# A vision transformer with a state-space layer and experts: the attention exponentials turned by a product with the identity in place of the transpose mode

## The chip, the cores and the metric

The kernel runs on one core of a Trainium2 chip. The metric is the device time of one execution in microseconds (us); lower is better. Engines: TensorE (PE in the profile, its weight loads PEld), VectorE (DVE), ScalarE (ACT), GpSimd (POOL), and SyncE (SP), which issues most transfers.

## The reference, cut to what matters

128 images are cut into 196 patches each; with a class token that makes T = 197 tokens of 128 features. Two transformer blocks with 8 heads of 16 features follow, then a two-way state-space (Mamba) layer, a layer norm, and a routed mixture of 64 experts. The part that the change touches is the attention of the two blocks, all in float32:

```python
q, k, v = jnp.moveaxis(qkv, 2, 0)
scale = 1.0 / float(np.sqrt(D_HEAD))
attn = jnp.einsum('bthd,bshd->bhts', q, k) * scale
attn = jax.nn.softmax(attn, axis=-1)
out = jnp.einsum('bhts,bshd->bthd', attn, v).reshape(Bx, Tx, C)
```

## The kernel before

The kernel takes two images at a time, which makes 64 steps. A step carries three things at once: block 0 of the transformer for image pair i + 2 (called r = 0), block 1 for pair i + 1 (r = 1), and the state-space layer for pair i. Each engine has one instruction stream, laid down by `loop`: it goes through the list `STAGES` (the transformer's stages of both blocks, interleaved by hand) and after each stage puts those units of the state-space layer (`UNITS`) that the table `PLACE` gives to that place of that engine. So the order within an engine is fixed, and an instruction that waits holds back all behind it on its engine.

The attention of one block goes in ROUNDS = 8 rounds, n = 0 to 7: a round is one half of the 197 queries (99 rows, `CT`) and two of the eight heads. For each round, block r and image b of the pair there are two stages. They share one PSUM bank, psS[2 * r + b], so there are four such chains (r and b each 0 or 1), and in each of them a round must have left the bank before the next one enters:

- `score`: TensorE multiplies queries and masked keys, 99 x 394 (L1029); VectorE takes the minimum over each head's 197 columns (L759); ScalarE writes the exponentials to P (L588, one instruction for each of two heads).
- `turn`: TensorE turns the two 99 x 197 blocks of P, in four pieces of 99 x 99, into the same PSUM bank (L1036); ScalarE copies the bank, 99 x 396, to PTs (L594). The next round's `score` of that bank waits for the copy.

TensorE's `turn` waits on p_ready, which ScalarE raises after the second exponential; its last piece raises round_done, on which ScalarE's copy waits. After each half of the rounds `value` multiplies the turned exponentials with V (L1047). In a step there are 32 turns (2 blocks, 8 rounds, 2 images), which is 128 pieces, and over 64 steps 2048 turns and 8192 pieces.

Between those stages TensorE's stream holds the state-space layer's sums (`sum_`, L1119), its projections (L1092, L1103, L1111), the merge with HB and YS (L1135 to L1137), and the transformer's dense products (L1003, L1008, L1013 to L1018, L1053 to L1079). VectorE's holds the scans (L843) and the products around them (L834, L848, L852), ScalarE's the decays (L664). After the 64 steps a loop over pairs of experts runs (L1166 to L1176), and a final layer norm.

Of the kernel before, what the change touches and what calls it, by code (L numbers as in the profile page):

```python
# [24 lines left out]
CT = 99  # L25
# [93 lines left out]
def vit_mamba_moe(nc, patches, weights, vectors, consts, bcsel_d, gate_b, w13, w2, out):  # L119
# [12 lines left out]
    with ctx:  # L132
        def sb(name, shape, dt=f32):
            return ctx.enter_context(nc.sbuf_tensor(name, shape, dt))
# [17 lines left out]
        def c(name, a=0, b=None):  # L152
            at, n = C_COLS[name]
            return cst[:, at + a:at + (n if b is None else b)]
# [20 lines left out]
        P = sb("P", [CT, 2, G, 2, TP])  # L175
# [60 lines left out]
        psS = ctx.enter_context(nc.psum_tensor("psS", [128, 4, 512], f32))  # L236
# [757 lines left out]
        def _(pe):  # L994
            mm = nc.tensor.matmul
# [35 lines left out]
            def turn(i, r, n, b):  # L1031
                pe.wait_ge(p_ready[r], i * ROUNDS * 4 + n * 4 + b + 1)
                for m in range(2):
                    for k in range(NQ):
                        at = (m * NQ + k) * CT
                        last = nc.tensor.transpose(psS[0:CT, 2 * r + b, at:at + CT], P[:, r, b, m, k * CT:(k + 1) * CT], c("ident")[0:CT, 0:CT])  # L1036
                last.then_inc(round_done[r], 1)

            def value(i, r, q):
# [100 lines left out]
            def route(i):  # L1140
# [9 lines left out]
                for q in range(NC4 + 1):  # L1150
                    for p in range(min(q + 1, NC4)):
                        last = mm(psB[0:CT, q * E:(q + 1) * E], (before_h if p == q else ones_h)[0:CT, 0:CT], selh[:, p, :], start=p == 0, stop=p == min(q, NC4 - 1))
                last.then_inc(pos_done, 1)

            loop(pe, "pe", {"conv": conv, "norm": norm, "qkv": qkv, "score": score, "turn": turn, "value": value, "den": den, "wo": wo,
                      "gate": gate, "up": up, "down": down},
                 {"project": project, "xproj": xproj, "dtproj": dtproj, "sum": sum_, "merge": merge, "leave": leave,
# [3 lines left out]
            with pe.Fori(0, E // 4) as e:  # L1161
                for b in range(2):
                    p = 2 * e + b
                    pe.wait_ge(gathered[b], e * 64 + 64)
                    for k in range(4):
                        last = nc.tensor.transpose(psS[:, 0, k * D:(k + 1) * D], ex[b][:, k, 0:D], c("ident"))  # L1166
# [3 lines left out]
                    for h in range(2):  # L1170
                        for k in range(2):
                            last = mm(psS[0:MD, 1 + k, h * CAP:(h + 1) * CAP], ew[b][:, h, k * MD:(k + 1) * MD], exT[:, h * CAP:(h + 1) * CAP], start=True, stop=True)  # L1172
                    last.then_inc(e13_done, 1)
                    pe.wait_ge(e_gated, p * 3 + 3)
                    for k in range(4):
                        last = mm(psS[:, 3, k * D:(k + 1) * D], ea[:, k * 128:(k + 1) * 128], ew[b][0:MD, k // 2, D:2 * D], start=True, stop=True)  # L1176
# [97 lines left out]
```

## Time and profile before

| | us |
|---|---|
| median of 3 runs | 10079.41 |
| lowest and highest | 10078.43, 10083.74 |
| the profiled execution | 10094.31 |
| its span, first to last instruction | 10092.0 |
| TensorE matmul busy | 7383.3 |
| VectorE busy | 7626.3 |
| ScalarE busy | 5955.2 |
| mean granted TensorE clock | 0.84 |

The rows below come from the profiled execution, which is 15 us over the median. The clock is a share of full speed, 2.4 GHz; TensorE has two levels here, 1.00 and 0.50. Matmuls overlap each other in the engine, so that the length of one record is more than what it adds; what one adds is read from where records start.

### The profile page before, as it was taken

The numbers are of one execution on the slowest core, as the hardware profiler recorded it, in microseconds if no ns is written. First come the engines' busy times: TensorE is split into PE (matmuls) and PEld (weight loads), VectorE is DVE, ScalarE is ACT, GpSimd is POOL, SyncE is SP. The second block draws the span as 40 slices with busy tenths as digits, with TensorE's granted clock in tenths as the row PEclk, the third lists the DMA queues.
The fourth block names the chain that finished last, engine by engine and source line by source line (L and its number), as shares of the span: only waits on it lengthen the run. The fifth ranks groups of instructions, "written<-read, shape, count | busy, mean of one in ns | idle before, by whom it ended". The sixth has DMA issues, their size and how long they took to land. (4 is left out here: it accounts for less than half of the span.)

```text
span 10092.0 us, 133690 instructions
## 1 busy us (share of the span) xinstructions
PE 7383.3 (73%) x40708; PEld 4223.1 (42%) x40708; DVE 7626.3 (76%) x10135; ACT 5955.2 (59%) x12843; POOL 893.7 (9%) x657
## 2 busy tenths in 40 slices
PE   6767777777777777777777777777777777777441
PEld 3444444444444444444444444444444444444221
DVE  3877878778877887778777877788778777887525
ACT  5565655666666666666666666666666666665211
POOL 0242423200000000000000000000000000000273
PEclk9888888888888888888888888888888888888655
DMA  3222322222322232223222322222222222222334
GB/s 128 99 88 89 105 82 101 96 99 98 109 102 93 98 109 106 92 95 114 104 89 95 114 104 96 94 109 104 96 97 106 104 96 102 101 110 96 86 61 126
DMA packets 284018, 1007.89 MB, mean 100 GB/s; under 512 B 45448, under 2 KB 135404, under 8 KB 275052
## 3 DMA queue, kind: packets, MB, share of 16 engines
q1 hardware_dynamic: 248556, 981.23, 26.9%
q0 software_dynamic: 34816, 21.19, 1.5%
q14 instruction: 625, 5.12, 0.2%
q8 instruction: 21, 0.34, 0.0%
HBM read 938.66 MB, written 63.58 MB: 99 GB/s over the span
## 5 line engine op out<-in xcount | busy, mean ns | idle before, releaser
L1036 PE MATMUL psS<-cst,P 99*99 99x99 f32 x8192 | 1211.6, 299 | 1100.7 <-ACT P L588 1081.1
L1029 PE MATMUL psS<-KM,Q 128*99 128x394 f32 x4096 | 1912.9, 608 | 133.8 <-ACT PTs L594 131.4
L588 ACT ACTIVATE P<-psS,least_s 99x197 f32<-99x197 f32 x4096 | 1424.3, 429 | 809.6 <-DVE least_s L759 794.7
L843 DVE TENSOR_TENSOR_SCAN hs<-dA,hs 128x1576 f32<-128x1576 f32 x512 | 1762.0, 3441 | 62.3
L1036 PEld LDWEIGHTS psS<-cst,P 99*99 99x99 f32 x8192 | 1036.8, 203 | 1642.3 <-ACT P L588 1473.8
L759 DVE TENSOR_REDUCE least_s<-psS 99x2 f32<-99x394 f32 x2048 | 1102.2, 562 | 682.6 <-PE psS L1029 646.4
L664 ACT ACTIVATE dA<-dt_,aneg 128x394 f32<-128x394 f32 x2048 | 1191.4, 635 | 39.3 <-DVE hs L843 39.3
L1029 PEld LDWEIGHTS psS<-KM,Q 128*99 128x99 f32 x4096 | 757.0, 205 | 943.4 <-issue 533.5
L594 ACT ACTIVATE PTs<-psS 99x396 f32<-99x396 f32 x2048 | 994.6, 520 | 238.4 <-PE psS L1036 238.3
L568 ACT ACTIVATE sq<-X 128x394 f32<-128x394 f32 x320 | 169.4, 530 | 1405.0 <-DVE X L788 759.7
L1119 PE MATMUL psY<-hs,cst 128*128 128x394 f32 x2048 | 882.1, 558 | 68.8 <-DVE hs L852 67.9
L848 DVE TENSOR_TENSOR hs<-hs,cr 128x1576 f32<-128x1576 f32 x512 | 917.8, 1793 | 0.0
L834 DVE TENSOR_TENSOR hs<-hs,u 128x1576 f32<-128x1576 f32 x512 | 916.5, 1790 | 0.0
L1066 PE MATMUL psS<-Hn,wts 128*115 128x394 f32 x1024 | 592.0, 721 | 304.5 <-DVE PTs L777 300.2
L484 POOL COPY HB<-H 128x394 f32<-128x394 f32 x64 | 32.9, 514 | 8450.0 <-PE psY L1137 8257.4
L1119 PEld LDWEIGHTS psY<-hs,cst 128*128 128x128 f32 x2048 | 405.3, 212 | 378.8 <-DVE hs L852 126.3
L582 ACT ACTIVATE KM<-psG,cst 128x396 f32<-128x396 f32 x1024 | 557.7, 613 | 0.0
L490 POOL DMA_INDIRECT slot_scratch<-toki,sloti x320 | 523.9, 1637 | 368.9 <-DVEq L946 266.8
L1066 PEld LDWEIGHTS psS<-Hn,wts 128*115 128x115 f32 x1024 | 262.2, 264 | 591.2 <-DVE PTs L777 355.9
L852 DVE TENSOR_TENSOR hs<-hs 128x788 f32<-128x788 f32 x512 | 492.0, 961 | 2.2
L1047 PE MATMUL psG<-PTs,V 99*32 99x99 f32 x16384 | 397.3, 251 | 58.8 <-ACT PTs L594 58.8
L1008 PE MATMUL psS<-sq,cst 128*128 128x394 f32 x640 | 289.0, 534 | 200.6 <-ACT sq L568 200.6
(186 smaller groups left out, 9798.3 us busy)
## 6 DMA issues: line engine op xcount, KB each, us to landing
hs<-bc_scratch SPq DMA_DIRECT2D x512, 788.0 KB, 4.2
cr<-bc_scratch SPq DMA_DIRECT2D x512, 788.0 KB, 5.6
pat<-patches SPq DMA_DIRECT2D x64, 1176.0 KB, 6.1
rows_scratch<-zeros SPq DMA_DIRECT2D x1, 19104.0 KB, 62.4
hs<-sum_scratch SPq DMA_DIRECT2D x24, 512.0 KB, 3.5
out<-hs SPq DMA_DIRECT2D x24, 512.0 KB, 2.6
sum_scratch<-HW SPq DMA_DIRECT2D x64, 148.5 KB
bc_scratch<-dtbc SPq DMA_DIRECT2D x128, 49.2 KB, 5.9
```

The lines of the kernel that those rows point to most:

```text
L582: last = nc.scalar.activation(KM[:, r, k, :, :].rearrange("p g t -> p (g t)"), psG[:, r, 0:2 * TP], ACT.Copy, scale=c("heads", k, k + 1))
L588: last = nc.scalar.activation(P[:, r, b, m, 0:T], psS[0:CT, 2 * r + b, m * T:(m + 1) * T], ACT.Exp, bias=least_s[:, r, b, m:m + 1], scale= ...
L594: nc.scalar.activation(PT[:, r, b, 2 * h:2 * h + 2, :, :].rearrange("p h c t -> p (h c t)"), psS[0:CT, 2 * r + b, 0:2 * TP], ACT.Copy).the ...
L664: last = nc.scalar.activation(dA[:, g % 2, k, :], dt_[:, d, :], ACT.Exp, scale=aneg[:, d, n:n + 1])
L759: nc.vector.tensor_reduce(least_s[:, r, b, :], psS[0:CT, 2 * r + b, 0:2 * T].rearrange("p (e t) -> p e t", e=2), axis=AX, op=ALU.min).then ...
L834: nc.vector.tensor_tensor(hs[:, g % HBUF, :, :], hs[:, g % HBUF, :, :], u[:, d, :].unsqueeze(1).to_broadcast([128, QN, N]), ALU.mult).then ...
L843: nc.vector.tensor_tensor_scan(h, dA[:, g % 2, :, :].rearrange("p n t -> p (n t)"), h, 0.0, ALU.mult, ALU.add).then_inc(scan_ready, 1)
L848: nc.vector.tensor_tensor(hs[:, g % HBUF, :, :], hs[:, g % HBUF, :, :], cr[:, g % CBUF, :, :], ALU.mult).then_inc(mul_done, 1)
L1029: mm(psS[0:CT, 2 * r + b, 0:2 * T].rearrange("p (e t) -> p e t", e=2), Q[:, r, b, q * CT:(q + 1) * CT], KM[:, r, 2 * h:2 * h + 2, b, 0:T], ...
L1036: last = nc.tensor.transpose(psS[0:CT, 2 * r + b, at:at + CT], P[:, r, b, m, k * CT:(k + 1) * CT], c("ident")[0:CT, 0:CT])
L1066: last = mm(to.rearrange("p (g t) -> p g t", g=G), w(f"{name}{r}", f * FW, (f + 1) * FW), Hn[:, r, :, 0:T], start=True, stop=True)
L1119: last = mm(psY[:, 0:N], c("ident"), hs[:, g % HBUF, k, :], start=q == 0 and k == 0, stop=False)
```

## The change

The four pieces of a turn are made by an ordinary matrix product, P as the stationary and the identity as the moving operand, in place of the instruction's transpose mode. Operands, destination, order, waits and semaphores stay as they were. `mm` is `nc.tensor.matmul`.

```diff
@@ -1033,7 +1033,7 @@
                 for m in range(2):
                     for k in range(NQ):
                         at = (m * NQ + k) * CT
-                        last = nc.tensor.transpose(psS[0:CT, 2 * r + b, at:at + CT], P[:, r, b, m, k * CT:(k + 1) * CT], c("ident")[0:CT, 0:CT])
+                        last = mm(psS[0:CT, 2 * r + b, at:at + CT], P[:, r, b, m, k * CT:(k + 1) * CT], c("ident")[0:CT, 0:CT], start=True, stop=True)
                 last.then_inc(round_done[r], 1)
```

## Rows read from the trace of the kernel before

**Rows 1.** The page: busy time of the engines, and 40 slices of the span.
```profile
PE 7383.3 (73%) x40708; PEld 4223.1 (42%) x40708; DVE 7626.3 (76%) x10135; ACT 5955.2 (59%) x12843; POOL 893.7 (9%) x657
...
PE   6767777777777777777777777777777777777441
...
DVE  3877878778877887778777877788778777887525
ACT  5565655666666666666666666666666666665211
...
PEclk9888888888888888888888888888888888888655
```

**Rows 2.** Groups of instructions by line, of PE: the last xN counts records.
```profile
L1029 PE MATMUL psS<-KM,Q 128*99 128x394 f32 x4096 | 1912.9, 608 | 133.8 <-ACT PTs L594 131.4 <-ACT KM L582 0.9 <-DVE V L755 0.8
L1036 PE MATMUL psS<-cst,P 99*99 99x99 f32 x8192 | 1211.6, 299 | 1100.7 <-ACT P L588 1081.1 <-issue 0.6
...
L1135 PE MATMUL psY<-cst,HB 128*99 128x128 f32 x512 | 97.9, 273 | 0.7 <-DVE YS L856 0.7
...
L1143 PE MATMUL psB<-cst,HW 99*128 99x99 f32 x40 | 6.6, 297 | 4.0 <-issue 4.0
```

**Rows 3.** Timeline of PE in three places: start, length, line, operands, records.
```profile
342.66 0.38 PE L1135 MATMUL psY<-cst,HB 128*99 128x128 f32 x2
342.88 0.38 PE L1136 MATMUL psY<-wts,YS 128*99 128x128 f32 x2
343.10 0.38 PE L1137 MATMUL psY<-wts,YS 128*99 128x128 f32 x2
...
5540.67 0.51 PE L1036 MATMUL psS<-cst,P 99*99 99x99 f32 x4
...
5592.45 2.32 PE L1036 MATMUL psS<-cst,P 99*99 99x99 f32 x12 [3.82 <-ACT P L588]
```

**Rows 4.** Weight loads of the same two kinds (PEld).
```profile
L1036 PEld LDWEIGHTS psS<-cst,P 99*99 99x99 f32 x8192 | 1036.8, 203 | 1642.3 <-ACT P L588 1473.8 <-issue 145.1
L1029 PEld LDWEIGHTS psS<-KM,Q 128*99 128x99 f32 x4096 | 757.0, 205 | 943.4 <-issue 533.5 <-ACT PTs L594 301.1 <-ACT KM L582 106.4
```

**Rows 5.** Waits over the span: waiter, releaser, us in total, times, longest.
```profile
PE psS L1036 <- ACT P L588: 1081.1, 536, 4.7
...
ACT PTs L594 <- PE psS L1036: 238.3, 411, 8.6
```

**Rows 6.** Three whole steps: busy us (records) of PE, PEld, DVE, ACT, POOL, clock, DMA.
```profile
7945.80:8092.40 146.60, 114.58 (x623) 65.85 (x622) 113.64 (x140) 91.48 (x197) 0.52 (x1) 0.84 0.27 99
8379.30:8520.60 141.30, 107.24 (x624) 61.84 (x623) 113.53 (x140) 91.00 (x197) 0.52 (x1) 0.89 0.28 103
5505.30:5648.60 143.30, 111.23 (x623) 63.34 (x622) 113.55 (x140) 91.13 (x197) 0.52 (x1) 0.87 0.28 101
```

**Rows 7.** The stretches ahead of each fall of the clock in the last of these steps.
```profile
5530.30:5533.70 3.40, 1.62 (x15) 1.45 (x16) 3.29 (x7) 3.19 (x10) 0.00 (x0) 1.00 0.21 55
5540.50:5543.90 3.40, 1.39 (x13) 1.06 (x12) 1.05 (x2) 3.40 (x8) 0.00 (x0) 1.00 0.00 0
5550.80:5554.20 3.40, 2.84 (x14) 1.36 (x12) 1.49 (x4) 3.34 (x8) 0.00 (x0) 1.00 0.43 115
5561.00:5564.40 3.40, 0.59 (x4) 0.43 (x4) 3.17 (x5) 1.46 (x4) 0.00 (x0) 1.00 0.89 347
5588.30:5591.70 3.40, 0.32 (x1) 0.00 (x0) 3.40 (x7) 1.81 (x6) 0.00 (x0) 1.00 0.41 169
5619.00:5622.40 3.40, 0.85 (x3) 0.56 (x4) 3.40 (x5) 1.12 (x3) 0.00 (x0) 1.00 0.02 7
5629.30:5632.70 3.40, 0.17 (x1) 0.00 (x0) 3.40 (x4) 1.80 (x3) 0.00 (x0) 1.00 0.68 222
```

**Rows 8.** Of the first three of those stretches, the turns' instructions (L1036) alone.
```profile
5530.30:5533.70 3.40, 1.62 (x15) 1.45 (x16) 1.00 0.21 55
5540.50:5543.90 3.40, 1.22 (x12) 1.06 (x11) 1.00 0.00 0
5550.80:5554.20 3.40, 0.94 (x8) 0.77 (x8) 1.00 0.43 115
```

**Rows 9.** The seven stretches at the low clock that followed these.
```profile
5533.70:5540.50 6.80, 6.16 (x16) 3.07 (x15) 2.58 (x5) 5.35 (x15) 0.00 (x0) 0.50 0.01 3
5543.90:5547.30 3.40, 3.26 (x8) 1.29 (x7) 1.01 (x2) 3.37 (x7) 0.00 (x0) 0.51 0.00 0
5554.20:5557.60 3.40, 3.33 (x9) 1.94 (x9) 3.07 (x6) 3.37 (x9) 0.00 (x0) 0.50 0.88 360
5564.40:5571.20 6.80, 4.77 (x16) 3.35 (x17) 6.66 (x6) 5.08 (x11) 0.00 (x0) 0.50 0.00 0
5591.70:5598.50 6.80, 6.05 (x21) 4.42 (x22) 6.46 (x4) 4.72 (x12) 0.00 (x0) 0.50 0.03 6
5622.40:5625.80 3.40, 3.40 (x7) 1.68 (x6) 3.40 (x3) 2.90 (x5) 0.00 (x0) 0.51 0.01 2
5632.70:5639.50 6.80, 5.44 (x9) 2.72 (x10) 6.46 (x8) 2.36 (x2) 0.00 (x0) 0.50 0.31 126
```

## The prediction, made before the changed kernel ran

> **What bounds the kernel now.** I read the page's busy times and slices first. No engine is full: TensorE's records cover 73% of the span, VectorE's 76%, ScalarE's 59%, and this stays level from the first tenth of the span to the tail [rows 1]. So the kernel is bound by the order of work across engines, and the question is how much of an added instruction comes out at the end. The last line of those slices is the second thing to see: TensorE's granted clock stands at 0.8 to 0.9 through the 64 steps, a mixture of its two levels, so the same instruction has two prices. I then read the groups by line, for the number of records per call, the timeline, for what one record adds at either level, the waits, for who stands behind a turn, and last the stretches of a few steps, for where the clock falls and what that is worth.
>
> **What is removed and added.** Removed: 8192 pieces in transpose mode. They show as 8192 records, one for each, and the 40 other transposes, L1143, show one each as well [rows 2]. Added: 8192 float32 products. A float32 product shows two records: L1135 is called 4 times a step, 256 times in all, and has 512; L1029 is called 32 times a step, 2048 times, and has 4096 [rows 2]. So I expect 16384 records of L1036 and as many weight loads.
>
> The price of a record. A product of 128 columns at the full clock begins 0.22 us before the next, so 0.11 for each of its records; two of them last 0.38, which leaves 0.16 of latency behind the last [rows 3]. A turn's four records last 0.51; less 0.16 that is 0.35, or 0.088 for each. Scaled to 99 columns, the product's record would be 0.11 x 99 / 128 = 0.085. The weight load is no cheaper for the transposes (203 ns beside 205 for L1029, both of 99 columns [rows 4]), and so I take a second record at the price of the first, 0.088. Below this stands 0.085, above it 0.11, if the unscaled price held. At the low clock twelve records last 2.32; less a latency of 0.16 to 0.33, that is 0.17 to 0.18 each [rows 3]; I take 0.17, about twice the other.
>
> The Trainium skill puts it otherwise. Its page TensorE: Matmul & The Clock Gate, section Terms, calls the transpose mode four times faster for FP32, and its page Perfetto Trace Analysis, section Optimizing Tensor Performance, says to make transposes as transposes and not as matmuls. The rows show a factor of two, in records and in time; by a factor of four a piece would gain 0.26 in place of 0.088.
>
> Per step, then. The clock was 0.87 in the plain step from 5505.3 [rows 6], which is 26% of the time at the low level. 128 added records cost 128 x (0.74 x 0.088 + 0.26 x 0.17) = 14.0 us of TensorE's time, in a step of 143.3.
>
> **How much of that passes on.** Behind a turn stand the copy L594 on ScalarE and, in TensorE's own stream, whatever comes next. If the copy is held by something else and TensorE has a pause coming, the 0.35 us (four records) vanish. From below: ScalarE stood idle until the turn's end ahead of 411 of the 2048 copies, which is 0.20 [rows 5]. From above: ahead of 536 of the 2048 turns TensorE stood idle for the exponentials [rows 5]; the other 1512, 0.74, came right behind other work of TensorE, which is then queued and hands a delay on. With neither row nearer, I take the middle, 0.47. The delay then goes to the next score of that bank, VectorE's minimum, the exponentials and the next turn, and, through TensorE's order, to the state-space sums L1119.
>
> **The clock.** In the step from 5505.3 the clock fell seven times. Ahead of the last four falls TensorE was nearly idle (0.17 to 0.85 us busy in 3.4), and of turns there was at most one; the change adds next to nothing there. Ahead of the first three it was busy for 1.62, 1.39 and 2.84 us, of which the turns were 1.62, 1.22 and 0.94 [rows 7, 8]. There were about four, three and two turns, and each gets 0.35 us longer, so those stretches come to 3.0, 2.4 and 3.5 us, all of it in products. I take it that these three falls don't happen. Behind them lay 6.8 + 3.4 + 3.4 = 13.6 of the 37.4 us at the low clock [rows 9].
>
> What is that worth? The step from 7945.8 took 146.6 us at a clock of 0.84, the one from 8379.3 took 141.3 at 0.89, with the same busy time of VectorE and ScalarE within 0.5 us [rows 6]. At the low level they spent 0.32 x 146.6 = 46.9 and 0.22 x 141.3 = 31.1 us. So 15.8 us fewer there went with 5.3 us less of the step, 0.34 for each. The gain is 13.6 x 0.34 = 4.6 us a step. Its bounds: nothing, if turns made as products hold the clock no better than as transposes; and 13.6 x 0.5 = 6.8, if all of the low stretches were TensorE's own time (it was busy for 12.75 of those 13.6 us [rows 9]).
>
> **The sum.** At the new clock (23.8 us low in a step of about 145, 16%) the added records cost 128 x (0.84 x 0.088 + 0.16 x 0.17) = 12.9 us; 0.47 of it is 6.1. Less 4.6 leaves +1.5 us a step, and +96 us over 64 steps. The tail after the steps has no turn. On the profiled execution's 10094 that makes 10190; this execution is 15 over the median, so about 10175, +1.0%. The bounds together: 0.20 x 12.9 - 6.8 = -4.2 a step, 9810; and 0.74 x 14.0 = +10.4 a step with no gain from the clock, 10742.
>
> **The rivals.**
>
> - *The clock comes back further, and the kernel is faster.* The low stretches at 5564.4 and 5591.7 lasted 6.8 us each though TensorE was busy, largely with turns after the wait for exponentials [rows 3, 9]. With products in place of transposes they may end after half of that. Then 20.4 us of low clock go, worth 6.9 a step, against 6.1: -0.8 a step, 10030; with a pass share of 0.20 it would be -4.3, 9800. For it: every turn at the low clock is a queue of TensorE, which is just what keeps the engine occupied. Against it: the scans leave TensorE without any work ahead of four falls, and products don't change that. It decides from 18 us fewer at the low clock, a mean clock in a step of about 0.93. Beside this stands the skill's page TensorE: Matmul & The Clock Gate, section Part 4: PE-mode transpose, by which the full clock does not engage for transposes; the stretch before 5554.2, busy for 2.84 us with 0.94 of turns in it and yet followed by a fall, agrees in part, while the stretch of turns alone, 1.62 of 3.4 us, can't tell it from plain idleness. By that rule the time would be this rival's, 10030.
> - *The clock gives nothing.* A fall comes from the waits for exponentials, and these stay. Then 14.0 x 0.47 = 6.6 a step, 10500, up to 10742 at the upper share. For it: the low stretches with most turns come after a wait of 3.82 us [rows 3], not after turns. Against it: the first three falls.
> - *A product costs four records' time.* Then a piece gains 0.26, 33.8 us a step; 0.47 of it is 15.9, less 4.6 is +11.3 a step, some 10800. Against it: L1135 to L1137. It is the skill's factor above (TensorE: Matmul & The Clock Gate, Terms) taken at its word.
> - *It is hidden, or nothing changes.* The two effects cancel (the cost passes at 0.36), or the product is issued as the same single record. The second is held off by every float32 product of the trace, which has two [rows 2]. 10079.
>
> **How the numbers follow.** A measurement of this kernel can tell about 0.2%, or 20 us, from no change. Chances: the forecast, slower by 0.2% to 3.5%, 0.45; faster through the clock 0.27; the two cancel or nothing changes 0.13; no gain from the clock 0.12; four records' time 0.03. So faster 0.27, within 0.2% 0.13, slower 0.60. The range, 9920 to 10490, leaves out the lower part of the faster case (0.08) and most of the last two (0.12). The likeliest case's own range is 10100 to 10430. Its two terms have opposite signs and nearly the same size, so the sum is poorly known although each step is near a row.
>
> **What the profile after would show.** 16384 records of L1036, some 0.088 us apart at the full clock and 0.17 at the low; four records more in each turn, the turn 0.35 us longer. TensorE's busy time up by some 800 us. The mean clock in a plain step near 0.92 in place of 0.87, and falls gone after stretches that hold turns, but not in the scans' pauses. More copies that wait for the turn than 411. If the clock stays at 0.87, the second rival holds; if it is at 0.93 or above, the first. The prediction is wrong if the share that passes is far from a half, which only the length of the step tells.

## The result, and the profile after

| | before | changed |
|---|---|---|
| median, us | 10081.58 (8 runs) | 10514.8 (8 runs) |
| lowest and highest | 10072.07, 10098.13 | 10509.75, 10518.1 |
| span of the profiled execution | 10092.0 | 10525.6 |
| mean granted clock over it | 0.840 | 0.842 |

The ratio is 1.0429, with a 95% interval of 1.0417 to 1.044: slower by 433 us, 6.8 us a step. The forecast, 10175, and its range, up to 10490, both missed. The rival "the clock gives nothing" was priced at 10500.

The page of the changed kernel (to be read against [rows 1]):

```profile
PE 7971.0 (76%) x48900; PEld 5065.0 (48%) x48900; DVE 7632.1 (73%) x10135; ACT 5974.2 (57%) x12843; POOL 848.3 (8%) x657
...
PEclk9888888888888888888888888888888888888655
...
L1036 PE MATMUL psS<-cst,P 99*99 99x99 f32 x16384 | 2136.0, 296 | 938.5 <-ACT P L588 922.0
L1036 PEld LDWEIGHTS psS<-cst,P 99*99 99x99 f32 x16384 | 1957.5, 206 | 1414.4 <-ACT P L588 1242.7
...
L1029 PE MATMUL psS<-KM,Q 128*99 128x394 f32 x4096 | 1684.4, 550 | 9.0 <-ACT PTs L594 7.3
```

L1036 has 8192 records more, and nothing else has more; the row of clock digits is the old one, slice for slice. TensorE's busy time grew by 588 us, less than L1036's own 924, partly because the scores L1029 fell from 608 to 550 ns each: fewer of them run at the low clock (661 of 4096 records in place of 1255). VectorE and ScalarE do the same work as before in a longer span.

The waits (waiter, releaser, us in total, times, longest), to be read against [rows 5]:

```profile
PE psS L1036 <- ACT P L588: 922.0, 360, 4.3
...
ACT PTs L594 <- PE psS L1036: 533.1, 797, 9.3
```

Now 797 copies wait for the turn in place of 411, and only 360 turns find TensorE idle in place of 536.

The price of a record shows in the timeline of PE, at the full clock (first row, 8 records from 5808.78 on) and at the low one (second row; its first record or two still ran at the full one):

```profile
5808.78 0.94 PE L1036 MATMUL psS<-cst,P 99*99 99x99 f32 x8
...
5789.20 5.89 PE L1036 MATMUL psS<-cst,P 99*99 99x99 f32 x32 [2.32 <-ACT P L588]
```

Less the latency of the last, 0.16 and 0.33, that is 0.098 for each record (between two groups of another line) and 0.174. Within a turn the records start 0.088 and 0.167 us apart (medians over the trace), as forecast.

Two whole steps of the changed kernel, in the columns of [rows 6]:

```profile
5762.60:5912.60 150.00, 119.93 (x750) 76.60 (x751) 113.45 (x141) 91.34 (x197) 0.52 (x1) 0.88 0.27 98
6663.30:6813.60 150.30, 120.30 (x751) 76.58 (x751) 113.88 (x141) 91.53 (x197) 0.52 (x1) 0.86 0.27 97
```

A step takes 150 us where it took 143.3, at a clock still near 0.87. The stretches ahead of each fall of the clock in the first of them, then the turns' part (L1036) of the first two, then the low stretches that followed (to be read against [rows 7], [rows 8] and [rows 9]):

```profile
5786.10:5789.50 3.40, 1.08 (x6) 0.42 (x5) 2.96 (x8) 1.06 (x4) 0.00 (x0) 1.00 0.12 30
5799.70:5803.10 3.40, 1.64 (x19) 1.47 (x18) 0.82 (x2) 3.40 (x10) 0.00 (x0) 1.00 0.00 0
5816.80:5820.20 3.40, 0.79 (x3) 0.13 (x1) 3.27 (x8) 3.37 (x9) 0.00 (x0) 1.00 1.02 397
5847.50:5850.90 3.40, 1.34 (x5) 0.35 (x3) 3.40 (x4) 0.43 (x3) 0.00 (x0) 1.00 0.87 352
5891.90:5895.30 3.40, 0.09 (x1) 0.09 (x1) 3.40 (x6) 1.52 (x3) 0.00 (x0) 1.00 0.97 391
5908.90:5912.30 3.40, 0.68 (x3) 0.05 (x1) 1.35 (x3) 1.12 (x2) 0.00 (x0) 1.00 0.03 7
...
5786.10:5789.50 3.40, 0.30 (x3) 0.30 (x4) 1.00 0.12 30
5799.70:5803.10 3.40, 1.64 (x19) 1.47 (x18) 1.00 0.00 0
...
5789.50:5796.30 6.80, 6.66 (x35) 5.67 (x34) 3.06 (x6) 5.44 (x14) 0.00 (x0) 0.50 0.07 18
5803.10:5806.50 3.40, 3.40 (x11) 1.88 (x10) 0.60 (x2) 3.34 (x7) 0.00 (x0) 0.50 0.00 0
5820.20:5830.40 10.20, 6.94 (x34) 6.10 (x35) 9.08 (x8) 5.71 (x14) 0.00 (x0) 0.50 0.30 116
5850.90:5857.70 6.80, 4.58 (x25) 4.50 (x26) 6.68 (x7) 4.02 (x12) 0.00 (x0) 0.50 0.01 4
5895.30:5898.70 3.40, 3.40 (x6) 1.70 (x7) 3.40 (x4) 0.94 (x1) 0.00 (x0) 0.50 0.01 2
5912.30:5919.20 6.90, 5.01 (x8) 2.60 (x9) 2.33 (x2) 0.00 (x0) 0.00 (x0) 0.51 0.03 6
```

Six falls in place of seven, and 37.5 us at the low clock in place of 37.4. The third fall of [rows 7] is gone. (The sixth begins at the step's very end; its like, from the step before, opens this step at the low clock.) The first is still there: the pause of 2.32 us before the first turn is the old pause, and the longer turns come after it, 32 records of them in the low stretch. The second is still there behind a stretch busy for 1.64 us. And the stretch from 5820.2 now stays low for 10.2 us, where its like lasted 6.8.

The step is no exception. Fifty steps of each trace hold TensorE's plain number of records (622 before, 750 now). In their mean the clock fell 6.8 times a step before and 6.0 times now, but a step spent 37.8 us of 143.5 at the low clock before and 39.4 of 150.4 now. The first fall came by the end of the first turn in 47 of the 50 steps, right behind its pause; in 28 of the 50 before, it came only at the score behind the turns.

### The profile page after: what moved, and what is told of

Same layout as the page of the kernel before. It is cut to its first block and busy times, and to the rows that moved or that the text cites. A ratio compares the mean times of both kernels' runs of the same rounds, so it can differ in the third digit from the quotient of the medians.

```text
span 10525.6 us, 150074 instructions
## 1 busy us (share of the span) xinstructions
PE 7971.0 (76%) x48900; PEld 5065.0 (48%) x48900; DVE 7632.1 (73%) x10135; ACT 5974.2 (57%) x12843; POOL 848.3 (8%) x657
## 5 line engine op out<-in xcount | busy, mean ns | idle before, releaser
L1036 PE MATMUL psS<-cst,P 99*99 99x99 f32 x16384 | 2136.0, 296 | 938.5 <-ACT P L588 922.0
L1036 PEld LDWEIGHTS psS<-cst,P 99*99 99x99 f32 x16384 | 1957.5, 206 | 1414.4 <-ACT P L588 1242.7
L1029 PE MATMUL psS<-KM,Q 128*99 128x394 f32 x4096 | 1684.4, 550 | 9.0 <-ACT PTs L594 7.3
L594 ACT ACTIVATE PTs<-psS 99x396 f32<-99x396 f32 x2048 | 1003.2, 510 | 533.2 <-PE psS L1036 533.1
L1029 PEld LDWEIGHTS psS<-KM,Q 128*99 128x99 f32 x4096 | 704.2, 189 | 669.4 <-issue 490.5
L1119 PE MATMUL psY<-hs,cst 128*128 128x394 f32 x2048 | 812.6, 520 | 104.1 <-DVE hs L852 103.8
L1066 PE MATMUL psS<-Hn,wts 128*115 128x394 f32 x1024 | 492.1, 612 | 351.8 <-DVE PTs L777 342.8
L1003 PE MATMUL psS<-pat,wts 128*128 128x392 f32 x768 | 431.3, 720 | 279.1 <-issue 260.8
L490 POOL DMA_INDIRECT slot_scratch<-toki,sloti x320 | 477.9, 1494 | 375.1 <-DVEq L946 273.8
L1066 PEld LDWEIGHTS psS<-Hn,wts 128*115 128x115 f32 x1024 | 210.7, 218 | 592.7 <-DVE PTs L777 403.1
L1003 PEld LDWEIGHTS psS<-pat,wts 128*128 128x128 f32 x768 | 209.9, 282 | 500.2 <-issue 459.1
```

Source lines behind the costliest of these rows:

```text
L594: nc.scalar.activation(PT[:, r, b, 2 * h:2 * h + 2, :, :].rearrange("p h c t -> p (h c t)"), psS[0:CT, 2 * r + b, 0:2 * TP], ACT.Copy).the ...
L1003: last = mm(psS[:, 0, 0:G * NP], w("conv", k * D, (k + 1) * D), pat[:, k, :], start=k == 0, stop=k == KP - 1)
L1029: mm(psS[0:CT, 2 * r + b, 0:2 * T].rearrange("p (e t) -> p e t", e=2), Q[:, r, b, q * CT:(q + 1) * CT], KM[:, r, 2 * h:2 * h + 2, b, 0:T], ...
L1036: last = mm(psS[0:CT, 2 * r + b, at:at + CT], P[:, r, b, m, k * CT:(k + 1) * CT], c("ident")[0:CT, 0:CT], start=True, stop=True)
L1066: last = mm(to.rearrange("p (g t) -> p g t", g=G), w(f"{name}{r}", f * FW, (f + 1) * FW), Hn[:, r, :, 0:T], start=True, stop=True)
L1119: last = mm(psY[:, 0:N], c("ident"), hs[:, g % HBUF, k, :], start=q == 0 and k == 0, stop=False)
```

## The experiments

All are timed against the kernel before, in the same job; where it isn't said otherwise, an edit starts from the kernel before. The clock is the mean over the profiled execution; the us at the low clock in a plain step, where they are given, are means over 50 steps of the run's trace, as above.

**e1: the product's time without the product.**

```diff
-                        last = nc.tensor.transpose(psS[...], P[...], c("ident")[0:CT, 0:CT])
+                        for _ in range(2):
+                            last = nc.tensor.transpose(psS[...], P[...], c("ident")[0:CT, 0:CT])
```

> Each of the 8192 pieces is made twice in transpose mode, into the same place (the second writes the same values). That is the product's TensorE time, a second record of 0.088 or 0.17 us, without its kind. Theory A (only the added TensorE time counts): 10515 within 60, clock 0.84, as the changed kernel. Rival B (products hold the full clock better than transposes, so that part of the product's price came back): the clock falls under 0.82 and the time is over 10620.

Measured: 10516.11, ratio 1.0438 (1.042 to 1.0455), clock 0.842. Its group of L1036 (here line 1037):

```profile
L1037 PE MATMUL psS<-cst,P 99*99 99x99 f32 x16384 | 2131.1, 295 | 944.8 <-ACT P L588 928.8 <-issue 0.2
```

Records, busy time, waits, clock and time are the changed kernel's. So what the change costs is the second record and nothing else, and rival B fell: for the clock a float32 transpose is as good as a product.

**e2 and e8: products in one block only.** e2 has `if r:` ahead of the product and the transpose in the other branch; e8 has `if not r:`.

> Products for transformer block 1 alone, transposes for block 0: half of the added records. Theory A (a constant share of the added time passes on): half of the loss, about 10300. Rival C (slack absorbs the first part, so the loss is convex): under 10200. Rival D (block 1 is the one on the path, as it carries more stages): over 10400.

> Products for block 0 alone, the other half of e2_block1 (+100). If the loss is convex in the added work: again about +100, 10180, though both together cost +437. If the blocks differ and costs add up: +330, 10410.

Measured: e2 10177.88, ratio 1.0105 (1.0088 to 1.0122), clock 0.848. e8 10267.27, 1.0189 (1.0171 to 1.0206), clock 0.845. That is 106 and 190 us by the ratios, 296 together, where both at once cost 433 in the changed kernel (1.0429). The loss is convex, though not as strongly as e2 alone made it look, and the blocks differ; I had 10180 or 10410 for e8, and it came between.

**e5, e9: products' time by rounds.** e5 doubles the transposes from round 3 on (`for _ in range(1 + (n >= 3))`), e9 has products where `n < 3`.

> Transposes as before, and in the 20 turns a step of rounds 3 to 7 each piece made twice in place: 80 of the 128 added records, inside the turn, so that both the copy behind it and TensorE's next work are late. In proportion to all 128 (+437) it is +273, 10350; with the convexity that block 1 alone showed (+100 for half) about +160, 10240.

> Products in the 12 turns a step of rounds 0 to 2, transposes in the other 20: 48 of the 128 added records. If what the records cost depends on their place and adds up, it is what e5_late_in left over, 437 - 155 = +280, 10355. If the loss is convex in the whole: three eighths of 437 at most, +160, rather +60 to +120.

Measured: e5 10227.96, 1.0151 (1.0134 to 1.0168), clock 0.854. e9 10054.72, 0.9985 (0.9975 to 0.9995), clock 0.854. The 48 records of the first three rounds cost nothing at all, below every figure that I had for them, and the 80 others 155 us, while all 128 cost 433. In both the clock did come back somewhat (0.854; 32.2 us of a plain step at the low clock in e9 and 34.3 in e5, where it was 37.8), as I had forecast for the whole.

**e6, e7: the same 80 records out of the turn.** In e6 they stand behind the flag, in e7 ahead of the wait:

```diff
             def turn(i, r, n, b):
+                # e7: the loop below stands here
                 pe.wait_ge(p_ready[r], i * ROUNDS * 4 + n * 4 + b + 1)
...
                 last.then_inc(round_done[r], 1)
+                for k in range(4 if n >= 3 else 0):
+                    nc.tensor.transpose(psB[0:CT, k * CT:(k + 1) * CT], c("mean")[0:CT, 0:CT], c("ident")[0:CT, 0:CT])
```

> The same 80 records a step, but behind the turn's flag: 4 transposes of a constant into the free bank psB, so that the copy L594 is not late and only TensorE's next work is. They compute nothing that is used. Theory G (the delay goes on through TensorE's own order): as e5_late_in, within 40. Theory H (it goes on through the late copy): near 10080, at most a third of that run's loss.

> The same 80 records ahead of the turn's wait for the exponentials. Where TensorE stands idle there, they cost nothing and fill the pause. Theory G: less than e6_late_after but not nothing, as 0.7 of the turns come without a pause: +60 to +150. If they keep the clock up more than they cost: under 10080, at a mean clock over 0.85.

Measured: e6 10277.28, 1.0202 (1.0181 to 1.0222), clock 0.842. e7 10238.96, 1.0163 (1.0146 to 1.018), clock 0.847. Taking the copy L594 out of the delay saves nothing: theory H fell. G holds in that the delay goes on through TensorE's fixed order, but e6 is 49 us over e5 and not within 40; it spends 38.8 us of a plain step at the low clock where e5 spends 34.3, which may be the reason. Ahead of the wait the records cost 164 us by the ratio, a little above what I had expected; in the kernel before, 1512 of the 2048 turns found no pause before them.

**e3, e4, e12: what the low clock costs.** Idle products in TensorE's regular pauses, 19 a step; e4 is the same on the changed kernel, and e12 has 12 a step (1, 2, 2, 2, 2, 3). The cut shows `turn`; `norm` and `up` begin with `warm` in the same way.

```diff
+            IDLE = {("turn", 1, 0, 0): 2, ("turn", 0, 3, 0): 2, ("turn", 0, 3, 1): 4, ("turn", 1, 6, 0): 4, ("norm", 0, 1): 3, ("up", 1): 4}
+            def warm(*key):
+                for _ in range(IDLE.get(key, 0)):
+                    mm(psB[:, 0:394], c("ident"), cst[:, 0:394], start=True, stop=True)
             def turn(i, r, n, b):
+                warm("turn", r, n, b)
                 pe.wait_ge(p_ready[r], i * ROUNDS * 4 + n * 4 + b + 1)
```

> The kernel before, with 19 idle products a step (128x394 float32, 0.66 us each at the full clock, into the free bank psB) put ahead of the waits at which TensorE regularly stands idle for 2 to 5 us: four turns, one norm, one up. They compute nothing that is used. Theory A' (a us at the low clock costs a third to a half of a us): the clock goes to 0.93 or more and the step falls by 6 to 12 us, 9300 to 9700. Rival E (the low clock lies where other engines bind, and costs nothing): clock up, time 10080 within 60. Rival F: the fillers end too late and hold the real work: slower than 10140.

> The changed kernel with the same 19 idle products a step. Theory A': what kept the clock's gain away are TensorE's pauses, which the change does not fill; with them filled the clock goes to 0.93 or more and the time to 9600 to 10050, under the kernel before. Rival E: 10515 within 60 although the clock is up. If it gains more than the transposes' version does, products have more to win from the clock.

> e3_warm_transposes with 12 idle products a step in place of 19, at the same six waits. If the pauses' length decides whether the clock falls: half of that gain, 10010, clock 0.88. If the 19 held real work: as fast or faster, 9900 to 9943.

Measured: e3 9942.71, 0.9872 (0.9855 to 0.9888), clock 0.909. e4 10039.43, 0.9967 (0.9955 to 0.9978), clock 0.918. e12 9993.38, 0.9928 (0.991 to 0.9946), clock 0.880. The groups of the turns (here line 1044) and of the idle products, e3 and then e4:

```profile
L1044 PE MATMUL psS<-cst,P 99*99 99x99 f32 x8192 | 1053.8, 269 | 735.1 <-ACT P L588 723.2
L1010 PE MATMUL psB<-cst 128*128 128x394 f32 x2432 | 906.4, 512 | 0.0
```

```profile
L1044 PE MATMUL psS<-cst,P 99*99 99x99 f32 x16384 | 1773.5, 263 | 522.4 <-ACT P L588 515.3 <-issue 0.9
L1010 PE MATMUL psB<-cst 128*128 128x394 f32 x2432 | 907.4, 513 | 0.0
```

More work on TensorE, and a shorter kernel: 135 us with the transposes, and 475 with the products, which are then 0.3% faster than the kernel before. Theory A' is right in its sign in both, and in its size for the products only (10039, within 9600 to 10050, at the slow end); for the transposes it gave 9300 to 9700, and the gain was 2.1 us a step in place of 6 to 12. The clock stayed under its 0.93 in both. With 12 fillers the gain is smaller (77 us) and the clock lower, as forecast if the fillers act by the clock.

**e11: the same fillers as transposes.**

```diff
-                    mm(psB[:, 0:394], c("ident"), cst[:, 0:394], start=True, stop=True)
+                    for j in range(6):
+                        nc.tensor.transpose(psB[:, (j % 3) * D:(j % 3 + 1) * D], c("mean"), c("ident"))
```

> e3_warm_transposes with each idle product replaced by six transposes of a 128x128 constant, the same 0.66 us of TensorE's time in the same places. If float32 transposes hold the clock as products do: 9943 within 40, clock 0.91. If they don't engage it: clock at most 0.86 and the time at or over 10080.

Measured: 9960.67, 0.9892 (0.9873 to 0.9911), clock 0.907. Idle transposes do what idle products do (the time is 18 us over e3's, within the 40). With e1 this settles it: the Trainium skill's rule (TensorE: Matmul & The Clock Gate, Part 4: PE-mode transpose) that the full clock doesn't engage for transposes does not hold for these float32 ones, where 0.907 stands beside 0.909 and 0.842 beside 0.842.

**e13, e14: turns at the low clock and turns at the full one.** Products where `n in (3, 6)`, and where `n in (4, 5)`.

> Products in rounds 3 and 6 alone (8 turns, 32 added records a step). In the kernel before, 7 of these 8 turns ran at the low clock in 0.92 or more of the steps, the eighth in 0.02. Theory I (full price at the low clock): up to 32 x 0.17 = 5.4 us a step less what the low stretches give back, +150 to +330, 10220 to 10400. Theory J (one share for all, 0.48): 2.5 us a step, +160 at most; with the convexity seen, +50 to +100.

> Products in rounds 4 and 5 alone, again 8 turns and 32 records; before, none of these ran at the low clock. Theory I: at most +40, 10110, perhaps nothing. Theory J: 32 x 0.088 x 0.48 = 1.4 us a step, +85.

Measured: e13 10231.98, 1.0132 (1.0117 to 1.0148), clock 0.847. e14 10159.85, 1.0063 (1.005 to 1.0077), clock 0.830. The group of the products (line 1037) in e13 and in e14:

```profile
L1037 PE MATMUL psS<-cst,P 99*99 99x99 f32 x4096 | 636.4, 336 | 642.3 <-ACT P L588 642.2
```

```profile
L1037 PE MATMUL psS<-cst,P 99*99 99x99 f32 x4096 | 411.4, 254 | 10.1 <-ACT P L588 5.5
```

Same count, 336 ns a record beside 254: two thirds of the first ran at the low clock (2668 of 4096), and all but 18 of the second at the full one. They cost 133 and 64 us by the ratios, 2.1 and 1.0 a step. Over the time that they add (21 x 0.167 + 11 x 0.088 = 4.5 and 32 x 0.088 = 2.8) that is 0.47 and 0.36. Theory I, full price at the low clock and nothing at the full one, missed in both: e13 lies just under its range when set against this job's 10093 (+133 for +150 or more), and e14 is over its +40. Theory J had +160 at most and +85, and both came under; e13 is over the +50 to +100 that it gave with the convexity.

But the two runs don't part the records' own cost from the clock's. A plain step spent 35.4 us at the low clock in e13 and 42.0 in e14, where it was 37.8. So a part of e14's loss is likely the lower clock's, and its records by themselves then cost less than 64 us; how much less isn't shown. That a record costs twice as much at the low clock because it lasts twice as long fits these runs, and isn't shown by them either.

**e10, e15, e16: more fillers.** e10 and e16 are transposes with 34 idle products a step, e15 is the changed kernel with e16's. e16's table (`project` begins with `warm` too):

```diff
+            IDLE = {("turn", 1, 0, 0): 3, ("turn", 0, 3, 0): 4, ("turn", 0, 3, 1): 6, ("turn", 1, 6, 0): 5, ("turn", 0, 7, 0): 2, ("norm", 0, 1): 4, ("up", 1): 7, ("project", 0, 0): 3}
```

> The kernel before with 34 idle products a step in place of e3_warm_transposes' 19, at three more waits (a project, two more turns) and more of them at four. If the clock is still the larger part: clock 0.94, 9800 to 9900, faster than e3_warm_transposes' 9943. If TensorE's order now is: 9950 to 10100, as each us of filler that outlives its pause holds the real work.

> The transposes with the same 34 idle products: e10_warm2 without the three ahead of one turn of round 1, with more ahead of a turn of round 0 and one of round 3. 9850 to 9900, clock 0.92 to 0.93, faster than both kernels.

> The changed kernel with 34 idle products a step at eight waits, placed as in e16_warm3_transposes. Theory I: 9920 to 9990, within 120 of e16, as few low stretches are left for the products to be dear in. If the idle products now hold real work (the products leave shorter pauses): slower than e4's 10039.

Measured: e10 9875.49, 0.9812 (0.9794 to 0.9829), clock 0.925. e16 9868.21, 0.9775 (0.9761 to 0.979), clock 0.932. e15 10124.77, 1.0031 (1.0019 to 1.0043), clock 0.942. From 2200 to 9000, inside the steps, before and in e16:

```profile
2200.00:9000.00 6800.00, 5266.63 (x29409) 3002.20 (x29408) 5370.26 (x6635) 4317.33 (x9329) 24.72 (x48) 0.87 0.28 100
```

```profile
2200.00:9000.00 6800.00, 5943.70 (x33676) 3384.29 (x33675) 5495.72 (x6826) 4392.13 (x9627) 25.34 (x49) 0.97 0.28 104
```

In the same 6800 us VectorE gets 125 us more of its work done. e16 beats both kernels by 2.2% and 6.2%, with transposes and 4352 more records that compute nothing. It is to be preferred to e10, whose three idle products ahead of a round-1 turn write psB in the routed steps at a place where no semaphore keeps them behind VectorE's reads of it. With the products in the same place the time is 257 us longer (e15), at a clock of 0.942. A plain step of e15 spends 5.5 us at the low clock and one of e16 7.7, so that here the clock has hardly a part: 4.0 us a step for 128 x 0.088 = 11.3 added. The second record isn't free at the full clock either, though with 19 fillers the difference was 97 us. Theory I's 9920 to 9990 for e15 missed. e15 is slower than e4 (1.0031 beside 0.9967 of the kernel before) at a higher clock, so the idle products now seem to outlive their pauses; less idle time is left ahead of the turns, 304 us where e4 had 522:

```profile
L1044 PE MATMUL psS<-cst,P 99*99 99x99 f32 x16384 | 1736.5, 260 | 304.1 <-ACT P L588 296.3 <-issue 0.8
```

## Why the prediction was wrong, point by point

- *Two records for one, at 0.088 and 0.17.* Right: 16384 records, and e1, which adds the time alone, gives the changed kernel's time to 2 us. The Trainium skill's factor of four (TensorE: Matmul & The Clock Gate, Terms) is two here; the advice of the Trainium skill (Perfetto Trace Analysis, Optimizing Tensor Performance) to make transposes as transposes is borne out.
- *14.0 us a step at the old clock, of which 0.47 passes.* Right as it stands, with luck: 0.47 was the middle of two bounds. The clock stayed, so the whole 14.0 counts, and 6.8 of it passed: 0.48. It is no constant, though: 0.36 and 0.47 (e14, e13, with the clock's part in them), nothing for 48 records (e9), less for each block alone than for both. The lower bound of 0.20, from the copies that waited, was not a bound; e6 shows why, as the copies aren't the way that the delay takes.
- *The clock gives 4.6 us a step back.* This step failed, and alone it explains the miss: without it the same sum gives 6.6 us a step, 10500. It had two factors. The first is what failed, 13.6 us fewer at the low clock: there were none, 39.4 us a plain step where it was 37.8. I took a stretch's busy time as if the longer turns were added to it. But the first fall comes from the pause before the turns, which the change leaves as it is; the longer turns run after it, at the low clock, and that comes too late. One of the three falls did go, and other low stretches grew by as much. The second factor was 0.34 us for each us at the low clock, from two steps that differed by chance. In e3 the low time over the execution went from 0.32 x 10092 = 3229 to 0.182 x 9939 = 1809, and 153 us of the profiled span with it: 0.11, the fillers' own cost included. With the products it is 488 of 1680 (from 3326 to 1646, e4), 0.29. So for the changed kernel, which the sum was about, this factor was nearly right (13.6 us would have given back 3.9), and for the kernel before, from whose steps I took it, three times too high.
- *The forecast of signs of it.* Asked for were 16384 records, 797 copies over 411 and a clock near 0.92; the first two came, the third named the second rival. The busy time grew by 588 in place of 800.
- *The rivals.* "The clock gives nothing" was the right one, at 10500 and with a chance of 0.12. For it I had cited that the low stretches with most turns follow a wait and not a turn. That was the stronger reason of the two, and e3, where filled waits bring the clock up with the turns unchanged, shows it. The rival of a faster kernel wanted the two low stretches of 6.8 us from 5564.4 and 5591.7 to end sooner; their likes lasted 10.2 and 6.8. The rule named beside it is refuted by e1 and e11. The rival of four records' time was priced too low in its own terms: its 33.8 us a step takes every record at the full clock, and in the mixture used for the 14.0 it would be 42.0, some 11050.
- *What stays open.* Why the parts don't add up: e9's records cost -15 us and e5's +155, both at 0.854, where together with the clock at 0.842 they cost 433. That both parts kept some of the clock's gain that the whole lost is seen; why the whole lost it was not tried. The difference between products and transposes, 97 us with 19 fillers and 257 with 34, isn't explained step by step either.

## What to carry to other kernels

A float32 product in place of a transpose issues two records for one, so price it as that much more of TensorE's time, and where the engine's order is fixed and no engine is full, expect a part of it in the end: here nothing to a half, by where the records stood. Don't count on longer work to keep the clock up: here it did somewhat in two parts of the change (e5, e9) and not in the whole. Look at what a fall follows; if it is a pause that waits on another engine, work put into that pause is what helped most here. Where TensorE's pauses are regular and a PSUM bank is free, idle products there are worth a try.

## What the runs showed of the hardware

- A kernel got faster by 2.2% through 34 useless products a step (e16), as the granted clock rose from 0.84 to 0.93.
- For the clock, float32 transposes count as products do: 0.907 beside 0.909 as fillers, 0.842 beside 0.842 as work.
- Added records of one kind cost nothing in one set of places (e9, 48 a step) and 155 us in another (e5, 80 a step).
